# Attention stage: row sums on VectorE, f16 high parts on ScalarE, the constant row folded into the values

## The chip, the cores and the metric

The kernel runs on one core of a Trainium2 chip. The metric is the device time of one execution in microseconds (us); lower is better. The kernel before was timed three times.

## The reference

One decoder layer on 4096 rows of 512 features, with a context of 3202 rows. A linear attention with a convolution comes first, then the cross attention that this change is about, then a feed-forward part of width 2048, each on the layer-normed sum so far:

```
x = x + attn(layernorm(x))                       # linear attention + 3-tap convolution
kp = ctx @ Wk.T ; vp = ctx @ Wv.T + bv ; qp = layernorm(x) @ Wq.T + bq
probs = softmax(qp @ kp.T / sqrt(512))           # 4096 x 3202
x = x + (probs @ vp) @ Wo.T + bo
x = x + gelu(layernorm(x) @ bw1.T + b1) @ bw2.T + b2
```

The bias terms of the values and of the output are the same for every row, and each row of `probs` sums to 1. So `bv @ Wo.T + bo` is one constant row that can be added to the result, or to each value row before the product.

## The kernel before

The work runs in five stages: A (keys of the linear attention), B (its queries and the convolution), S (products of weights, and from the context the keys `kp` and values `vp`, with `Wq` and `Wo` folded in), C (cross attention), D (feed-forward). A product in nearly full precision is made of three f16 matmuls (`mm3`, lines 160 to 162): each operand is split into an f16 high part and an f16 low part (the rest), and high by high, high by low and low by high are added in one PSUM bank.

Stage C works on 8 blocks (`n`) of 512 queries. The 3202 keys are 25 tiles (`t`, `KT`) of 128, and 2 keys left over that go a way of their own (the tail). For a block, the scores lie transposed, keys on the partitions, 512 queries along the row, in `c_S[:, t, :]` (f32). For each block:

- TensorE's `scores(n)` makes 25 tiles of 12 matmuls; ScalarE copies each out of its bank with the key bias (line 981); VectorE keeps a running maximum over the tiles (line 1341). `turn_max` transposes the maximum, VectorE reduces it to one column per 128 queries, multiplies it into four diagonal matrices (line 1360), and `spread_max` (line 1719) multiplies these by ones, which puts each query's maximum on all partitions, in bank 7. VectorE copies that to SBUF (line 1366).
- VectorE subtracts it from tile t (line 1370), ScalarE takes the exponential in place (line 986), VectorE casts it to the f16 high part `c_ph` (line 1375) and subtracts for the low part `c_pl` (line 1377). High and low parts stand in rings of 5 (`RING`). GpSimd adds the exponentials up into `c_sum` (lines 797 and 800).
- TensorE's `pv(n, t)` multiplies tile t with the values, 12 matmuls into banks 0 to 3; it waits for the low part of tile t. `sums(n)` turns `c_sum` into row sums; VectorE takes the reciprocal and, bank by bank, scales the result and adds it to the residual `c_x` (line 1407). The constant row `attn_row` was added to `c_x` before by GpSimd (line 792).

The order on each engine is written out by hand, and each engine takes its instructions strictly in that order. TensorE goes, for block n: `pv` 0 to 20, `scores(n+1)`, `pv` 21, `turn_max`, `pv` 22, `spread_max`, `pv` 23, `sums`, `pv` 24, then `pv` 0 of block n+1. Ahead of `pv` 5 stand four small transposes for the tail (line 1753), behind `pv` 11 four tail matmuls (line 1764), ahead of `pv` 12 the 16 transposes of the next block's normed input (`tensor_turn`, line 225) into banks 4 to 7, which ScalarE (line 232, at its tile 19) and VectorE (line 237, at its tile 21) split into f16 parts.

VectorE goes through a block in steps: step t is the subtraction of tile t, then cast and low part of tile t-1. Between the steps stand other things: after step 5 the tail (lines 1387 to 1392), after step 8 the statistics of the next block's layer norm (lines 187 to 195), after step 11 its rstd and normed values (lines 201 to 214), after step 21 the low parts of the transposed input. Two blocks are one pass of a loop that runs three times; the last two blocks are written out behind it.

## Time and profile before

| | us |
|---|---|
| median of 3 runs | 2391.61 |
| lowest and highest | 2384.4 and 2391.63 |
| span of the profiled execution | 2386.9 |
| TensorE busy | 2226.3 (93%) |
| VectorE busy | 1637.9 (69%) |
| ScalarE busy | 694.0 (29%) |
| GpSimd busy | 698.2 (29%) |

The page gives no time for the profiled execution other than its span; it lies between the lowest and the highest run. Busy times are shares of the span. Matmuls are pipelined, so each shows some 0.38 us while a new one starts every 0.216 us, and a busy TensorE does not mean that it loses nothing. Instructions of VectorE overlap a little as well: what counts in a row of them is the time from start to start. Stage C lies between about 767 and 1924 us of the span.

### The profile page before, as it was taken

The numbers are of one execution on the slowest core, as the hardware profiler recorded it, in microseconds if no ns is written. First come the engines' busy times: TensorE is split into PE (matmuls) and PEld (weight loads), VectorE is DVE, ScalarE is ACT, GpSimd is POOL, SyncE is SP. The second block draws the span as 40 slices with busy tenths as digits, with TensorE's granted clock in tenths as the row PEclk, the third lists the DMA queues.
The fourth block names the chain that finished last, engine by engine and source line by source line (L and its number), as shares of the span: only waits on it lengthen the run. The fifth ranks groups of instructions, "written<-read, shape, count | busy, mean of one in ns | idle before, by whom it ended". The sixth has DMA issues, their size and how long they took to land.

```text
span 2386.9 us, 31097 instructions
## 1 busy us (share of the span) xinstructions
PE 2226.3 (93%) x11244; PEld 1070.0 (45%) x11244; DVE 1637.9 (69%) x2459; ACT 694.0 (29%) x1017; POOL 698.2 (29%) x469
## 2 busy tenths in 40 slices
PE   6787899898999989999999999999999999999998
PEld 3444444344545434444444444444444444444443
DVE  7887999998344295773948659295683965556663
ACT  3342233232233222222222223222222222323231
POOL 4666655643000042240413315042240421111110
PEclk9997999899999999999999999999999999999999
DMA  7433323442110000100001010010100210101000
GB/s 253 141 105 126 117 106 132 150 147 99 68 57 15 4 1 1 36 1 19 18 1 36 1 37 1 1 36 1 36 1 8 99 40 36 35 35 35 35 36 36
DMA packets 70334, 127.73 MB, mean 54 GB/s; under 512 B 5191, under 2 KB 30285, under 8 KB 69197
## 3 DMA queue, kind: packets, MB, share of 16 engines
q1 hardware_dynamic: 67772, 113.63, 13.8%
q0 software_dynamic: 1152, 8.39, 1.0%
q10 hardware_dynamic: 1296, 4.20, 0.4%
q8 instruction: 71, 1.16, 0.2%
q14 instruction: 43, 0.34, 0.0%
HBM read 88.39 MB, written 37.81 MB: 53 GB/s over the span
## 4 chain that ended last, share of the span: by engine, by line
PE 64%; DVE 19%; issue 7%; ACT 1%; DVEq 0%; ACTq 0%
PE bank L160 14%; PE bank L161 13%; PE bank L162 13%; PE bank L1813 9%; PE bank L1799 9%; DVE arena L1370 5%; DVE arena L1182 2%; DVE arena L1200 2%; PE bank L1613 1%; PE bank L225 1%; DVE arena L1375 1%; DVE arena L1205 1%; DVE stats L187 1%; DVE arena L1157 1%; DVE arena L1227 1%
## 5 line engine op out<-in xcount | busy, mean ns | idle before, releaser
L160 PE MATMUL bank<-arena 128*128 128x512 f16 (+1 forms) x2456 | 905.8, 374 | 91.1 <-DVE arena L1182 42.7
L161 PE MATMUL bank<-arena 128*128 128x512 f16 (+1 forms) x2456 | 904.7, 373 | 0.0
L162 PE MATMUL bank<-arena 128*128 128x512 f16 (+1 forms) x2456 | 902.4, 373 | 0.0
L160 PEld LDWEIGHTS bank<-arena 128*128 128x128 f16 x2456 | 241.3, 99 | 397.8 <-DVE arena L1377 74.6
L162 PEld LDWEIGHTS bank<-arena 128*128 128x128 f16 x2456 | 240.6, 99 | 283.5 <-issue 17.9
L1341 DVE TENSOR_TENSOR arena<-arena 128x512 f32<-128x512 f32 x184 | 134.0, 728 | 329.1 <-ACT arena L981 328.9
L161 PEld LDWEIGHTS bank<-arena 128*128 128x128 f16 x2456 | 240.6, 99 | 262.3 <-issue 16.1
L800 POOL TENSOR_TENSOR arena<-arena 128x512 f32<-128x512 f32 x184 | 256.9, 1396 | 316.1 <-ACT arena L986 315.4
L1370 DVE TENSOR_TENSOR arena<-arena 128x512 f32<-128x512 f32 x200 | 283.0, 1418 | 4.5 <-issue 4.2
L986 ACT ACTIVATE arena<-arena 128x512 f32<-128x512 f32 x200 | 125.9, 631 | 461.7 <-DVE arena L1370 460.6
L981 ACT ACTIVATE arena<-bank,key_bias 128x512 f32<-128x512 f32 x200 | 137.3, 686 | 363.3 <-PE bank L162 363.2
L1799 PE MATMUL bank<-arena 128*128 128x512 f16 x1024 | 239.1, 379 | 0.0
L1813 PE MATMUL bank<-arena 128*128 128x512 f16 x1024 | 238.0, 379 | 0.0
L1452 DVE CAST arena<-arena 128x512 f16<-128x512 f32 x128 | 69.8, 545 | 150.7 <-ACT arena L1031 150.7
L1031 ACT ACTIVATE arena<-bank,b_col,alpha 128x512 f32<-128x512 f32 x128 | 98.5, 777 | 251.5 <-PE bank L1813 236.2
L797 POOL TENSOR_TENSOR arena<-arena 128x512 f32<-128x512 f32 x8 | 10.5, 1314 | 515.1 <-PE bank L1736 448.2
L1377 DVE TENSOR_TENSOR arena<-arena 128x512 f16<-128x512 f32 x200 | 152.7, 763 | 6.8
L1813 PEld LDWEIGHTS bank<-arena 128*128 128x128 f16 x1024 | 100.1, 98 | 120.9 <-DVE arena L237 1.7
L1799 PEld LDWEIGHTS bank<-arena 128*128 128x128 f16 x1024 | 100.2, 98 | 119.3
L812 POOL TENSOR_TENSOR arena<-arena 128x512 f32<-128x512 f32 x32 | 48.9, 1556 | 334.8 <-DVE arena L214 321.2
L792 POOL TENSOR_TENSOR arena<-arena,attn_row 128x512 f32<-128x512 f32 x32 | 50.2, 1599 | 204.9 <-DVE tail_bias L1329 204.9
L1050 DVE SCALAR_TENSOR_TENSOR arena<-bank,arena 128x512 f32 (+4 forms) x63 | 41.2, 656 | 97.0 <-ACT arena L944 41.0
(167 smaller groups left out, 2161.0 us busy)
## 6 DMA issues: line engine op xcount, KB each, us to landing
arena<-x SPq DMA_DIRECT2D x32, 1024.0 KB, 7.1
x<-arena SPq DMA_DIRECT2D x16, 1024.0 KB, 4.3
arena<-ffn_w POOLq DMA_DIRECT2D x8, 1024.0 KB, 5.2
out<-arena SPq DMA_DIRECT2D x8, 1024.0 KB, 4.3
arena<-ctxT SPq DMA_DIRECT2D x6, 1024.0 KB, 5.1
arena<-xT_hi SPq DMA_DIRECT2D x8, 514.0 KB, 8.2
arena<-xT_lo SPq DMA_DIRECT2D x8, 514.0 KB, 9.2
arena<-cos SPq DMA_DIRECT2D x8, 512.0 KB, 4.1
```

The lines of the kernel that those rows point to most:

```text
L160: pe.matmul(out, w[0], x[0], start=first, stop=False)
L161: pe.matmul(out, w[0], x[1], start=False, stop=False)
L162: return pe.matmul(out, w[1], x[0], start=False, stop=last)
L800: nc.gpsimd.tensor_tensor(c_sum, c_sum, c_S[:, t, :], ALU.add).then_inc(c_add, 1)
L981: nc.scalar.activation(c_S[:, t, :], bank[4 + t % 3][:, :], ACT.Identity, bias=key_bias[:, t:t + 1]).then_inc(c_s, 1)
L986: nc.scalar.activation(c_S[:, t, :], c_S[:, t, :], ACT.Exp, scale=SCALE).then_inc(c_exp, 1)
L1031: nc.scalar.activation(d_g[t % 2], bank[4 + t % 4][:, :], ACT.Gelu, bias=b1_col[:, t:t + 1], scale=alpha1[:, t:t + 1]).then_inc(d_gelu, 1)
L1341: nc.vector.tensor_tensor(c_mx, c_mx, c_S[:, t, :], ALU.max).then_inc(c_max, 1)
L1370: nc.vector.tensor_tensor(c_S[:, t, :], c_S[:, t, :], c_mb, ALU.subtract).then_inc(c_sub, 1)
L1377: nc.vector.tensor_tensor(c_pl[t % RING], c_S[:, t, :], c_ph[t % RING], ALU.subtract).then_inc(c_lo, 1)
L1799: mm = pe.matmul(bank[q][:, :], g[:, t, q * P:(q + 1) * P], d_w2[:, t, :], start=t == 0 and h == 0, stop=t == HT - 1 and h == 1)
L1813: mm = pe.matmul(bank[4 + t % 4][:, :], d_w1[:, j, t * P:(t + 1) * P], d_xT[0][h][:, j, :], start=j == 0 and h == 0, stop=j == CT - 1 and ...
```

## The change

- **Row sums**: GpSimd's additions into `c_sum` go to VectorE (`total`). GpSimd has no instruction in stage C any more.
- **High parts**: the f16 high part of the exponentials is made by ScalarE, right behind the exponential (with a wait on its own result and on the ring), and no longer cast by VectorE.
- **Maximum**: `spread_max` multiplies the maximum's column, broadcast as the stationary operand, by the identity; the four diagonal products on VectorE are gone. The subtraction reads bank 7 directly, and the copy to SBUF is gone. Bank 7 is therefore taken through the whole block.
- **Transposes of the next input**: since bank 7 is taken, 12 of them go to banks 4 to 6 ahead of `pv` 12, and the last four into bank 4 ahead of `pv` 16, once VectorE has made the first low part. ScalarE takes its parts at tiles 17 and 21, VectorE after steps 18 and 22. At the end of stage S, four of the sixteen transposes likewise stand last.
- **End of a block**: banks 0 and 1 are still scaled and added by VectorE; banks 2 and 3 are scaled by ScalarE into `c_part` (`scaled`), and VectorE adds them to the residual (`add_parts`) one step later. Step 2 of a block stands between the two.
- **Constant row**: `attn_row` is added to the values in stage S: VectorE reads the bank, scales, adds the row and writes f32 (`add_row`); ScalarE makes the high part from that and VectorE the low part.

Two engines at one place of the program, each before and after. First VectorE at the turn from one block to the next (inside the loop), before: the four bank reads, then steps.

```order
L1407 SCALAR_TENSOR_TENSOR arena<-bank,arena 128x512 [waits c_out]
L1404 REGISTER_ALU
L1407 SCALAR_TENSOR_TENSOR arena<-bank,arena 128x512 [waits c_out]
L1407 SCALAR_TENSOR_TENSOR arena<-bank,arena 128x512 [waits c_pv]
L1370 TENSOR_TENSOR arena<-arena 128x512
L1374 REGISTER_ALU [waits c_exp]
L1375 CAST arena<-arena 128x512 [waits c_pv]
L1377 TENSOR_TENSOR arena<-arena 128x512 [waits c_hi]
L1370 TENSOR_TENSOR arena<-arena 128x512
L1374 REGISTER_ALU [waits c_exp]
L1375 CAST arena<-arena 128x512 [waits c_pv]
L1377 TENSOR_TENSOR arena<-arena 128x512 [waits c_hi]
```

The same place in the changed kernel: L1457 is the bank read, L1418 the subtraction, L1424 and L1427 the sums, L1431 the low part, L1463 the late additions.

```order
L1457 SCALAR_TENSOR_TENSOR arena<-bank,arena 128x512 [waits c_out]
L1456 REGISTER_ALU
L1457 SCALAR_TENSOR_TENSOR arena<-bank,arena 128x512 [waits c_out]
L1418 TENSOR_TENSOR arena<-arena,bank 128x512
L1424 TENSOR_TENSOR arena<-arena 128x512 [waits c_rs,c_exp]
L1431 TENSOR_TENSOR arena<-arena 128x512 [waits c_hi]
L1463 TENSOR_TENSOR arena<-arena 128x512 [waits c_fin]
L1463 TENSOR_TENSOR arena<-arena,attn_row 128x512 [waits c_fin]
L1418 TENSOR_TENSOR arena<-arena,bank 128x512
L1426 ISA [waits c_exp]
L1427 TENSOR_TENSOR arena<-arena 128x512 [waits c_add]
L1431 TENSOR_TENSOR arena<-arena 128x512 [waits c_hi]
```

Two bank reads are left; a step keeps three large instructions, a sum standing where the cast stood, and the wait on the ring (`c_pv`) is gone from it.

ScalarE at the same turn, before: the last score copy (L981), exponentials (L986), the tail's exponential (L1000), and the square root of the layer norm (L219).

```order
L981 ACTIVATE arena<-bank,key_bias 128x512 [waits c_add]
L986 ACTIVATE arena<-arena 128x512 [waits c_sub] x4
L999 ISA
L1000 ACTIVATE arena<-arena 128x8 [waits c_tstep]
L986 ACTIVATE arena<-arena 128x512 [waits c_sub] x5
L218 ISA
L219 ACT_TABLE_LOAD
L219 ACTIVATE sd<-ve 128x4 [waits c_ln_step]
L986 ACT_TABLE_LOAD
L986 ACTIVATE arena<-arena 128x512 [waits c_sub] x2
```

The same in the changed kernel: L1007 is the exponential, L1010 the high part, L1020 the scaling of banks 2 and 3.

```order
L1007 ACTIVATE arena<-arena 128x512 [waits c_sub]
L1010 ACTIVATE arena<-arena 128x512 [waits c_pv,c_exp]
L1007 ACTIVATE arena<-arena 128x512 [waits c_sub]
L1010 ACTIVATE arena<-arena 128x512 [waits c_pv,c_exp]
L1013 ISA
L1014 ISA [waits c_ri]
L1017 ISA [waits c_x2]
L1020 ACTIVATE arena<-bank,arena 128x512 [waits c_out]
L1020 ACTIVATE attn_row<-bank,arena 128x512 [waits c_pv]
L1007 ACTIVATE arena<-arena 128x512 [waits c_sub]
L1010 ACTIVATE arena<-arena 128x512 [waits c_pv,c_exp]
L1007 ACTIVATE arena<-arena 128x512 [waits c_sub]
```

Each exponential is followed by a high part, and the wait on the ring now stands on ScalarE; the two scalings stand ahead of the exponential of tile 2.

The diff, cut to its core:

```diff
+            def tensor_turn_three(self, pe, n, par):
+                for s in range(SUB):
+                    pe.wait_ge(self.xn_ready, HEAD + n * 4 + s + 1)
+                    for j in range(CT - 1):
+                        last = pe.transpose(bank[4 + j][:, s * P:(s + 1) * P],
+                                            self.xn[par][:, s, j * P:(j + 1) * P], ident[:, :])
+                last.then_inc(self.turned, 1)
+
+            def tensor_turn_rest(self, pe, n, par):
+                pe.wait_ge(self.lo, HEAD + n * 4 + 1)
+                j = CT - 1
+                for s in range(SUB):
+                    last = pe.transpose(bank[4][:, s * P:(s + 1) * P],
+                                        self.xn[par][:, s, j * P:(j + 1) * P], ident[:, :])
+                last.then_inc(self.turned_rest, 1)
...
+            def scalar_hi_rest(self, act, n, par):
+                act.wait_ge(self.turned_rest, HEAD + n + 1)
+                self.hi_of_bank(bank[4][:, :], par, CT - 1)
...
+        c_part = [c.f32(C), attn_row[:, :]]
...
-            def body_c(i, last):
-                for u in range(2):
-                    n = 2 * i + u
-                    pool.wait_ge(Cn.xn_ready, HEAD + 4 * n + 4)
-                    for t in range(SUB):
-                        nc.gpsimd.tensor_tensor(c_x[u][:, t, :], c_x[u][:, t, :], attn_row[:, :], ALU.add).then_inc(c_xb, 1)
-                    pool.wait_ge(c_rs, HEAD + n)
-                    for t in range(1, KT):
-                        pool.wait_ge(c_exp, HEAD + KT * n + t + 1)
-                        if t == 1:
-                            nc.gpsimd.tensor_tensor(c_sum, c_S[:, 0, :], c_S[:, 1, :], ALU.add).then_inc(c_add, 1)
-                        else:
-                            pool.wait_ge(c_add, HEAD + (KT - 1) * n + t - 1)
-                            nc.gpsimd.tensor_tensor(c_sum, c_sum, c_S[:, t, :], ALU.add).then_inc(c_add, 1)
...
@@ ScalarE @@
-                    act.wait_ge(s_vps, HEAD + 4 * n + q + 1)
+                    act.wait_ge(s_vadd, HEAD + 4 * n + q + 1)
                     nc.scalar.activation(vp[0][:, bass.ds(4 * n + q, 1), :].rearrange("p a c -> p (a c)"),
-                                         bank[4 + q % 2][:, :], ACT.Copy, scale=1 / WS).then_inc(s_vhi, 1)
+                                         s_v32[q % 2], ACT.Copy).then_inc(s_vhi, 1)
...
             def exp(n, t):
                 act.wait_ge(c_sub, HEAD + KT * n + t + 1)
                 nc.scalar.activation(c_S[:, t, :], c_S[:, t, :], ACT.Exp, scale=SCALE).then_inc(c_exp, 1)
+                act.wait_ge(c_exp, HEAD + KT * n + t + 1)
+                act.wait_ge(c_pv, HEAD + KT * n + t - RING + 1)
+                nc.scalar.activation(c_ph[t % RING], c_S[:, t, :], ACT.Copy).then_inc(c_hi, 1)
+
+            def scaled(n):
+                act.wait_ge(c_ri, HEAD + 2 * n + 2)
+                act.wait_ge(c_x2, HEAD + 4 * n)
+                for q in (2, 3):
+                    if q < SUB - 1:
+                        act.wait_ge(c_out, HEAD + (SUB - 1) * n + q + 1)
+                    else:
+                        act.wait_ge(c_pv, HEAD + KT * n + KT)
+                    nc.scalar.activation(c_part[q - 2], bank[q][:, :], ACT.Copy,
+                                         scale=c_rinv[:, q:q + 1]).then_inc(c_fin, 1)
...
-                        if t == 19:
+                        if t == 17:
...
-                            nxt.scalar_hi(act, nn, 0)
+                            nxt.scalar_hi_three(act, nn, 0)
+                        if t == 21:
+                            nxt.scalar_hi_rest(act, nn, 0)
                         exp(n, t)
...
                         exp(n + 1, 1)
+                    scaled(n)
@@ VectorE @@
-                for q in range(SUB):
-                    last_op = nc.vector.tensor_scalar(c_diag[:, q, :], ident[:, :], c_mcol[:, q:q + 1], None, ALU.mult)
-                last_op.then_inc(c_mstep, 1)
...
                 dve.wait_ge(c_mps, HEAD + n + 1)
-                nc.vector.tensor_copy(c_mb, bank[7][:, :]).then_inc(c_mbd, 1)
-                dve.wait_ge(c_mbd, HEAD + n + 1)
 
             def sub(t):
-                nc.vector.tensor_tensor(c_S[:, t, :], c_S[:, t, :], c_mb, ALU.subtract).then_inc(c_sub, 1)
-
-            def split(n, t):
+                nc.vector.tensor_tensor(c_S[:, t, :], c_S[:, t, :], bank[7][:, :], ALU.subtract).then_inc(c_sub, 1)
+
+            def total(n, t):
                 dve.wait_ge(c_exp, HEAD + KT * n + t + 1)
-                dve.wait_ge(c_pv, HEAD + KT * n + t - RING + 1)
-                nc.vector.tensor_copy(c_ph[t % RING], c_S[:, t, :]).then_inc(c_hi, 1)
+                if t == 1:
+                    dve.wait_ge(c_rs, HEAD + n)
+                    nc.vector.tensor_tensor(c_sum, c_S[:, 0, :], c_S[:, 1, :], ALU.add).then_inc(c_add, 2)
+                elif t > 1:
+                    dve.wait_ge(c_add, HEAD + 2 * ((KT - 1) * n + t - 1))
+                    nc.vector.tensor_tensor(c_sum, c_sum, c_S[:, t, :], ALU.add).then_inc(c_add, 2)
+
+            def low(n, t):
                 dve.wait_ge(c_hi, HEAD + KT * n + t + 1)
                 nc.vector.tensor_tensor(c_pl[t % RING], c_S[:, t, :], c_ph[t % RING], ALU.subtract).then_inc(c_lo, 1)
...
-                dve.wait_ge(c_xb, HEAD + 4 * n + 4)
-                for q in range(SUB):
-                    if q < SUB - 1:
-                        dve.wait_ge(c_out, HEAD + (SUB - 1) * n + q + 1)
-                    else:
-                        dve.wait_ge(c_pv, HEAD + KT * n + KT)
+                for q in range(2):
+                    dve.wait_ge(c_out, HEAD + (SUB - 1) * n + q + 1)
                     nc.vector.scalar_tensor_tensor(out=c_x[u][:, q, :], in0=bank[q][:, :], scalar=c_rinv[:, q:q + 1],
                                                    in1=c_x[u][:, q, :], op0=ALU.mult, op1=ALU.add).then_inc(c_x2, 1)
+
+            def add_parts(n, u):
+                for q in (2, 3):
+                    dve.wait_ge(c_fin, HEAD + 2 * n + q - 1)
+                    nc.vector.tensor_tensor(c_x[u][:, q, :], c_x[u][:, q, :], c_part[q - 2], ALU.add).then_inc(c_x2, 1)
+
+            def step(n, t):
+                if t < KT:
+                    sub(t)
+                total(n, t - 1)
+                low(n, t - 1)
...
-                    for t in range(2, KT + 1):
-                        if t < KT:
-                            sub(t)
-                        split(n, t - 1)
+                    for t in range(3, KT + 1):
+                        step(n, t)
...
-                        if t == 21:
-                            nxt.vector_lo(dve, nn, 0)
+                        if t == 18:
+                            nxt.vector_lo_three(dve, nn, 0)
+                        if t == 22:
+                            nxt.vector_lo_rest(dve, nn, 0)
                     if more:
                         maximum(n + 1)
                         first(n + 1)
                     finish(n, u)
+                    if more:
+                        step(n + 1, 2)
+                    add_parts(n, u)
@@ TensorE @@
             def spread_max(n):
-                pe_block.wait_ge(c_mstep, HEAD + 3 * n + 3)
+                pe_block.wait_ge(c_mstep, HEAD + 2 * n + 2)
                 for q in range(SUB):
-                    mm = pe.matmul(bank[7][:, q * P:(q + 1) * P], ones[:, :], c_diag[:, q, :], start=True, stop=True)
+                    mm = pe.matmul(bank[7][:, q * P:(q + 1) * P], c_mcol[:, q:q + 1].to_broadcast([P, P]), ident[:, :],
+                                   start=True, stop=True)
...
-                                Cn.tensor_turn(pe_block, n + 1, 0)
+                                Cn.tensor_turn_three(pe_block, n + 1, 0)
...
+                        if t == 16:
+                            if more:
+                                Cn.tensor_turn_rest(pe_block, n + 1, 0)
```

## Rows read from the trace of the kernel before

**Rows 1.** Timeline, TensorE: start us, us, engine line op out<-in xcount [idle before <-releaser]
```profile
840.96 0.61 PE L160 MATMUL bank<-arena 128*128 128x512 f16 x1 [3.44 <-DVE arena L1377]
...
879.59 1.97 PE L225 MATMUL bank<-ident,arena 128*128 128x128 f32 x16
...
982.75 0.38 PE L160 MATMUL bank<-arena 128*128 128x512 f16 x1
...
985.12 0.38 PE L162 MATMUL bank<-arena 128*128 128x512 f16 x1
...
996.30 0.60 PE L1753 MATMUL bank<-ident,arena 128*6 128x128 f32 x4
...
1007.07 0.39 PE L160 MATMUL bank<-arena 128*128 128x512 f16 x1 [1.90 <-DVE arena L1377]
...
1017.82 0.39 PE L160 MATMUL bank<-arena 128*128 128x512 f16 x1 [2.59 <-DVE arena L1377]
...
1022.20 1.03 PE L1764 MATMUL bank<-tail_v,arena 6*128 6x512 f16 x4
1023.17 1.96 PE L225 MATMUL bank<-ident,arena 128*128 128x128 f32 x16
...
1887.20 1.96 PE L225 MATMUL bank<-ident,arena 128*128 128x128 f32 x16
```

**Rows 2.** Windows: us, PE, PEld, DVE, ACT, POOL busy (x), clock, DMA share, GB/s
```profile
993.00:994.00 1.00, 1.00 (x6) 0.30 (x5) 1.00 (x2) 0.25 (x1) 0.60 (x1) 1.00 0.16 59
1018.00:1021.00 3.00, 3.00 (x9) 1.10 (x8) 2.97 (x4) 0.63 (x1) 1.63 (x2) 0.56 0.00 0
```

**Rows 3.** Timeline, VectorE, one block from value product 0 on
```profile
981.04 2.73 DVE L1407 SCALAR_TENSOR_TENSOR arena<-bank,arena 128x512 f32<-128x512 f32 x4 [0.24 <-PE bank L162]
...
985.35 1.76 DVE L1370 TENSOR_TENSOR arena<-arena 128x512 f32<-128x512 f32 x1
987.03 0.41 DVE L1375 CAST arena<-arena 128x512 f16<-128x512 f32 x1
987.48 0.69 DVE L1377 TENSOR_TENSOR arena<-arena 128x512 f16<-128x512 f32 x1
988.09 1.76 DVE L1370 TENSOR_TENSOR arena<-arena 128x512 f32<-128x512 f32 x1
...
993.56 1.24 DVE L1387 CAST arena<-arena 128x8 f16<-128x8 f32 x1
...
995.13 0.68 DVE L1370 TENSOR_TENSOR arena<-arena 128x512 f32<-128x512 f32 x1
995.73 0.42 DVE L1375 CAST arena<-arena 128x512 f16<-128x512 f32 x1
...
1002.27 2.47 DVE L187 BATCH_NORM_STATS2 stats<-arena 128x6 f32<-128x512 f32 x4
...
1005.27 0.68 DVE L1370 TENSOR_TENSOR arena<-arena 128x512 f32<-128x512 f32 x1
...
1012.32 0.17 DVE L201 RECIPROCAL r<-sd 128x4 f32<-128x4 f32 x1
...
1016.01 0.68 DVE L1370 TENSOR_TENSOR arena<-arena 128x512 f32<-128x512 f32 x1
```

**Rows 4.** Timeline, GpSimd, the same stretch
```profile
985.20 1.36 POOL L800 TENSOR_TENSOR arena<-arena 128x512 f32<-128x512 f32 x1 [3.46 <-ACT arena L986]
```

**Rows 5.** Groups by line, ScalarE: busy us, mean ns | idle before
```profile
L986 ACT ACTIVATE arena<-arena 128x512 f32<-128x512 f32 x200 | 125.9, 631 | 461.7 <-DVE arena L1370 460.6
...
L937 ACT ACTIVATE arena<-arena 128x512 f16<-128x512 f32 (+1 forms) x28 | 14.0, 574 | 0.0
```

**Rows 6.** Timeline, VectorE, behind the loop's branch
```profile
1129.55 0.69 DVE L1370 TENSOR_TENSOR arena<-arena 128x512 f32<-128x512 f32 x1 [2.14 <-issue]
```

**Rows 7.** Timeline, VectorE, between the first spread and value product 0
```profile
835.43 0.88 DVE L1360 TENSOR_SCALAR arena<-ident,arena 128x128 f32<-128x128 f32 x4
...
837.56 0.69 DVE L1366 COPY arena<-bank 128x512 f32<-128x512 f32 x1 [1.18 <-PE bank L1719]
```

More of the change, by code:

```diff
@@ L383, in build @@
         s_kb = s.f32(4)
+        s_v32 = [s.f32(C) for _ in range(2)]
         assert s.at <= raw_at
@@ L1287, in kprime_lo, with add_row @@
                             1 / WS).then_inc(s_klo, 1)
+            def add_row(out, src, row):
+                return nc.vector.scalar_tensor_tensor(out=out, in0=src, scalar=1 / WS, in1=row, op0=ALU.mult, op1=ALU.add)
             def vprime_lo(n, nt):
-                for q in range(nt):
-                    dve.wait_ge(s_vhi, HEAD + 4 * n + q + 1)
-                    tile = bass.ds(4 * n + q, 1)
-                    lo_part(vp[1][:, tile, :].rearrange("p a c -> p (a c)"), bank[4 + q % 2][:, :],
-                            vp[0][:, tile, :].rearrange("p a c -> p (a c)"), 1 / WS).then_inc(s_vlo, 1)
+                for q in range(nt + 1):
+                    if q < nt:
+                        dve.wait_ge(s_vps, HEAD + 4 * n + q + 1)
+                        dve.wait_ge(s_vlo, HEAD + 4 * n + q - 1)
+                        add_row(s_v32[q % 2], bank[4 + q % 2][:, :], attn_row[:, :]).then_inc(s_vadd, 1)
+                    if q > 0:
+                        dve.wait_ge(s_vhi, HEAD + 4 * n + q)
+                        tile = bass.ds(4 * n + q - 1, 1)
+                        nc.vector.tensor_tensor(vp[1][:, tile, :].rearrange("p a c -> p (a c)"), s_v32[(q - 1) % 2],
+                                                vp[0][:, tile, :].rearrange("p a c -> p (a c)"),
+                                                ALU.subtract).then_inc(s_vlo, 1)
             def bias(n, nt, sums=bank[6]):
@@ L1381, in first @@
                 sub(1)
-                split(n, 0)
+                low(n, 0)
             def tail(n):
@@ L1412, in _ @@
             first(0)
+            step(0, 2)
             def body_c(i, last):
@@ L1684, in _ @@
             mm.then_inc(s_tps, 1)
+            Cn.tensor_turn_rest(pe_block, 0, 0)
             def scores(n):
```

81 lines of the change are left out of this document (52 added, 29 removed).

## The prediction

> **What bounds the kernel now.** First the page: TensorE is busy 93% of the span, and the chain that ended last is mostly its matmuls, but it also names VectorE's subtraction at line 1370, so I looked at where TensorE stands still. Its timeline over one block of the attention stage [rows 1] gives the size of that. Value product (pv) 0 of a block starts at 982.75, its twelfth matmul at 985.12: eleven intervals of 0.2155 us, so a pv is 2.59 us. Twelve of them, the small transposes ahead of pv 5 (0.64 with the gap behind them) and the tail matmuls behind pv 11 (1023.17 - 1022.20 = 0.97) make 32.64, and the transposes of the next input should start at 1015.39. They start at 1023.17. The block loses 7.78 us there, and the two large waits shown in it (1.90 ahead of pv 8, 2.59 ahead of pv 11) name VectorE's low part. The rest of the loss is that each pv starts 2.74 instead of 2.59 after the last one, and that pv 11 runs slowly: the granted clock is 0.56 right behind the long wait, near the 1.2 GHz level, and 1.00 in the earlier window, at 2.4 GHz [rows 2].
>
> VectorE's timeline says why [rows 3]. A step is subtraction, cast and low part: 985.35 to 987.03 to 987.48 to 988.09, that is 1.68 + 0.45 + 0.61 = 2.74 us, more than a pv. The subtraction of 1.76 is twice and a half the 0.68 of the one at 995.13. The difference is GpSimd's addition [rows 4]: it runs from 985.20 to 986.56, and the subtraction issued at 985.35 ends 0.55 behind it. Where no addition runs, start to start is 0.60 (995.13 to 995.73). ScalarE has a single exponential of 0.63 per step [rows 5], so it is far from a bound.
>
> How much is lost in the whole stage: the transposes start at 879.59 in block 0 and at 1887.20 in block 7 [rows 1], 1007.61 us for seven blocks. The period of block 1 is 1023.17 - 879.59 = 143.58, and 143.58 - 7.78 = 135.80 without its loss. Seven of these are 950.6, so 57.0 us are lost. Block 0 takes 879.59 - 840.96 = 38.63 from pv 0 to the transposes, 6.0 over the 32.64. In all 63 us stand to be won, and hardly more: what is left is TensorE without a gap.
>
> **The change, part by part.**
>
> **A VectorE step.** The subtraction now has one input in a bank. The four bank reads at 981.04 last 2.73 together and one 0.74, so they start every 0.66 [rows 3]. The sum is an f32 addition from SBUF, 0.60 start to start where GpSimd rests, and the low part stays 0.61. Cast out, sum in: 0.66 + 0.60 + 0.61 = 1.87 us against 2.59 of a pv. VectorE then gains 0.72 per step instead of losing 0.15. The bounds of the new sum are 0.60 and, as the subtraction beside GpSimd, 1.68; I take 0.60, since nothing runs on GpSimd in this stage any more.
>
> **ScalarE.** Exponential 0.63, high part like line 937's f16 copies, whose mean is 0.574 with a short form among them [rows 5]; I take 0.62. With the wait on itself some 1.3 us per step, half of a pv. The sum and low part of tile t-1 come 1.9 us behind its subtraction or later, so VectorE finds both ready. ScalarE's two scalings at the turn take about 0.65 each.
>
> A rule speaks against this part: the Trainium skill, "ScalarE: Activation LUTs", section "Rules for kernel authors", gives simple elementwise work to VectorE, as the faster engine. The trace agrees on the speed: VectorE's cast is 0.41 [rows 3], ScalarE's f16 copy about 0.6 [rows 5]. Followed here, with the sums on VectorE too, the step would be 1.87 + 0.45 = 2.32 us, still below 2.59, but 0.27 of gain per step would not pay for the bursts below; the saving would be roughly half. The sum goes by the rows: the engine with room does it.
>
> **The walk through one block**, on the clock of [rows 1, 3], with VectorE behind the sums of the old block at 981.04. Two bank reads to 982.37, step 2 to 984.24 (pv 1 may start at 985.34), two additions of parts to 985.46. ScalarE scales banks 2 and 3 until about 983.7, when pv 0 has not yet reached bank 3, then makes exponential and high part of tile 2 until 985.0. Step 3 ends at 987.33; pv 2 wants it at 987.92, a lead of 0.6. Step 5: 991.07 against 993.09. The tail stands in the row at 993.56 and takes 1.57, of which 1.24 is a cast that waits for GpSimd; I take 0.8. Step 8 ends at 997.48 against 1001.49, a lead of 4.0. The layer norm's statistics cost 3.0 (1002.27 to 1005.27): step 9 at 1002.35 against 1004.08, lead 1.7. Step 11: 1006.09 against 1009.25. rstd and normed values cost 3.7 (1012.32 to 1016.01), about 0.8 of it again beside GpSimd: step 12 ends between 1010.8 and 1011.7, and pv 11 wants it at 1011.84. So TensorE does not wait at all, with 0.2 to 1.0 us to spare. That margin is the weak point: ten steps lie ahead of it, so a step above 1.9 to 2.0 us brings a wait back. All 57.0 us go, and of block 0's 6.0 some 1.6 stay that the slow clock costs behind its first wait (0.44 of 3 us is 1.3 [rows 2], and a little after it): 4.4.
>
> **The load under it.** The statistics need the next block's rows, and these are loaded into the buffer that is stored at the end of the block before. The load's traffic ends within 993 to 994 [rows 2], some 9.5 us behind the last bank read (983.77). The last addition of parts is at 985.5, so the rows lie there at about 995, and VectorE wants them at 997.5. Covered by 2.5 us.
>
> **The split transposes.** The four ahead of pv 16 need VectorE's first low part behind step 18, two steps ahead of what pv 16 needs. From pv 12 on VectorE has gained 1.4 us of transposes and 0.72 per step, and reaches that low part some 4 us early. Cost in a block: nothing. At the end of stage S they stand last, and scores 0 waits for high part (0.62), low part (0.61) and two handovers, 1.6 us; adding the row ahead of the high part lengthens the last handovers there, 0.6 more: -2.2. Inside stage S the extra 25 additions of 0.66 stand beside 12 matmuls (2.59) each and cost nothing.
>
> **Ahead of pv 0.** In block 0 the chain from maximum to first low part is bare: the diagonals (835.43 to 836.22, 0.79) and the copy (0.73 with its gap) go [rows 7], the high part costs 0.2 more: +1.3. In later blocks this lies under pv 23 and 24.
>
> **The loop's branch.** Behind a pass, VectorE stands 2.14 us for nothing but issue [rows 6]. There are two such back edges, and the lead behind them is only 0.6, so I leave both whole: -4.3. (The Trainium skill, "Runtime: NRT & Kernel Launch", section "Instruction fetch mechanics", has it that a taken branch outside the fetched window stops the engine for a fetch. The trace agrees with 2.14. By it ScalarE's branch costs as much, and lies beside VectorE's: the sum would be the same.)
>
> **Sum**: 57.0 + 4.4 + 1.3 - 2.2 - 4.3 = 56.2 us. The profiled span is 2386.9, which leaves 2330.7; the median of the runs lies 4.7 above that span, and I carry this over: 2391.6 - 56.2 = 2335.4, say 2335.
>
> **Rivals.**
>
> *The bursts still bite.* The step costs 2.2 instead of 1.87, by handovers that the walk left out or a slower read of bank 7. For: the margin is under 1 us, and bank and SBUF forms of this kernel do differ by 0.06. Against: no row has such a form above 0.74 alone. Then ten steps lose 3.3 us, less the margin 2.5 of waiting per block, and with a wait the slow clock comes back, 1 to 1.5: 8 x 3.5 = 28 us of the gain are gone, 2363.
>
> *Nothing gained.* The 1.68 of the subtraction is not GpSimd's doing but that of ScalarE, which now works twice as long. Then the step is 0.66 + 1.0 + 0.61 or more, near the old one, and the time within a few us of before, 2391. Against: the addition's end and the subtraction's fit to the tenth of a us [rows 3, 4].
>
> *Slower: the sum takes the old price, and the split transposes make it worse.* If a sum costs 1.68, a step is 2.95, longer than a pv, and VectorE never gets ahead. Then TensorE stands ahead of pv 16 until VectorE is through two more steps and a low part: 2 x 2.95 + 0.6 = 6.5 us, and steps 2 to 12 lose 0.2 each to before, 2.3. Eight blocks: 70 us, 2391.6 + 70 - 2 = 2460. It decides where the step passes 2.59, a sum of 1.32. For: two SBUF inputs are just what was slow. Against: the same as above, and the 0.60 of such forms alone.
>
> **How the numbers follow.** Forecast 0.71, bursts 0.20, nothing gained 0.04, slower 0.05. The forecast's own spread is 2328 (all 63 us won) to 2346. The range reaches up to the second case: 2327 to 2363. A measurement of this kernel can tell 0.3%, 7 us, from no change. Faster 0.91, same 0.04, slower 0.05.
>
> **What would show it.** In the profile after: the large VectorE instructions of a step at 0.6 to 0.75 with no form above 1; a period of 136 us between the transposes ahead of pv 12; no wait of TensorE ahead of pv 8 and pv 11 and a clock near 1.00 through the stage; GpSimd empty there; a short wait ahead of scores 0; waits behind the two back edges. Waits ahead of pv 11 alone mean the second case. A wait ahead of pv 16 (line 242) means the last, and a sum above 1 us the third or last.

## The result, and the profile after

The changed kernel takes 2332.42 us (median of 4 runs, 2329.95 to 2333.84), the one before 2391.07 in the same comparison (2384.4 to 2391.63). The ratio is 0.9759, with a 95% interval of 0.9745 to 0.9772. The profiled execution took 2329.95 and its span is 2328.3, 58.6 less than the 2386.9 of before; the medians differ by 58.65, so the two traces are set against each other as they are.

TensorE's timeline of the changed kernel, at the places of [rows 1]; line 242 is the split-off transposes, line 234 the twelve ahead of `pv` 12. Columns as there: start us, us, engine line op, shapes, count, idle before.

```profile
767.88 0.39 PE L160 MATMUL bank<-arena 128*128 128x512 f16 x1 [1.42 <-DVE arena L250]
...
841.69 0.60 PE L160 MATMUL bank<-arena 128*128 128x512 f16 x1 [2.90 <-DVE arena L1431]
...
876.70 1.53 PE L234 MATMUL bank<-ident,arena 128*128 128x128 f32 x12
...
1012.43 1.53 PE L234 MATMUL bank<-ident,arena 128*128 128x128 f32 x12
...
1116.14 0.39 PE L160 MATMUL bank<-arena 128*128 128x512 f16 x1 [0.39 <-issue]
...
1828.52 1.53 PE L234 MATMUL bank<-ident,arena 128*128 128x128 f32 x12
```

The period is 1012.43 - 876.70 = 135.73, where it was 143.58. Seven blocks take 1828.52 - 876.70 = 951.8 against 1007.6: 55.8 us of gain. Block 0 takes 876.70 - 841.69 = 35.0 from `pv` 0 to the transposes against 38.6: 3.6. `pv` 0 of block 0 starts 0.7 later than before, and what lies behind the transposes of block 7 is 0.1 longer. That makes the 58.6.

The waits of TensorE in the attention stage, grouped by line and releaser (us in total, times, longest), first in the kernel before from 870 us on, then in the changed one from 841 us on.

```profile
PE bank L160 <- DVE arena L1377: 34.2, 16, 2.6
PE bank L160 <- DVE arena L1407: 1.4, 2, 0.8
```

```profile
PE bank L160 <- DVE arena L1431: 2.9, 1, 2.9
PE bank L160 <- issue: 1.1, 2, 0.7
```

The sixteen waits for the low part are gone. The 2.9 is the wait ahead of `pv` 0 of block 0, and the two for "issue" are the loop's branch. The waits are 35.6 of 57 us that the blocks had lost; the rest was the slow clock behind them and a VectorE step longer than a `pv`, which no row calls a wait.

VectorE's timeline of the changed kernel over the block that begins at 979.86, to be read against [rows 3]: line 1418 is the subtraction out of the bank, 1427 the sum, 1431 the low part, 1441 the tail's cast, 188 the statistics, 202 the first instruction of rstd.

```profile
987.85 0.16 DVE L1441 CAST arena<-arena 128x8 f16<-128x8 f32 x1
...
988.34 0.68 DVE L1418 TENSOR_TENSOR arena<-arena,bank 128x512 f32<-128x512 f32 x1
...
993.75 2.46 DVE L188 BATCH_NORM_STATS2 stats<-arena 128x6 f32<-128x512 f32 x4
...
996.74 0.68 DVE L1418 TENSOR_TENSOR arena<-arena,bank 128x512 f32<-128x512 f32 x1
...
1002.23 0.17 DVE L202 RECIPROCAL r<-sd 128x4 f32<-128x4 f32 x1
...
1005.05 0.68 DVE L1418 TENSOR_TENSOR arena<-arena,bank 128x512 f32<-128x512 f32 x1
1005.65 0.68 DVE L1427 TENSOR_TENSOR arena<-arena 128x512 f32<-128x512 f32 x1
1006.25 0.68 DVE L1431 TENSOR_TENSOR arena<-arena 128x512 f16<-128x512 f32 x1
1006.86 0.68 DVE L1418 TENSOR_TENSOR arena<-arena,bank 128x512 f32<-128x512 f32 x1
```

A step is 1005.05 to 1006.86, 1.8 us, and all three instructions start 0.60 apart. The tail's cast, 1.24 before, shows 0.16, and the tail lasts 0.49 (987.85 to 988.34). The low part that `pv` 11 wants is done by 1006.9. `pv` 11 starts at 1008.78 by the same timeline's matmuls, without a wait: 1.9 us to spare. (Three of the expectations below say 2.1 for this lead.)

The busy times of the page, for the table of before: TensorE 2209.8 (95%), VectorE 1473.4 (63%), ScalarE 822.6 (35%), GpSimd 381.0 (16%). VectorE is 164 us less busy although it has taken on the sums. The page's group of its subtraction says where most of that comes from, first before, then after (busy us, mean ns, idle before):

```profile
L1370 DVE TENSOR_TENSOR arena<-arena 128x512 f32<-128x512 f32 x200 | 283.0, 1418 | 4.5 <-issue 4.2
```

```profile
L1418 DVE TENSOR_TENSOR arena<-arena,bank 128x512 f32<-128x512 f32 x200 | 134.8, 677 | 19.9 <-PE bank L1785 17.3
```

The time that VectorE stood blocked in it had been counted as busy.

Windows of the changed kernel (us; busy time and count of TensorE, its weight loads, VectorE, ScalarE, GpSimd; clock; DMA share; GB/s): the 3 us behind the wait in block 0, the 3 after them, and one whole period.

```profile
841.69:844.69 3.00, 3.00 (x8) 1.07 (x9) 3.00 (x6) 2.21 (x4) 0.00 (x0) 0.50 0.02 5
844.69:847.69 3.00, 3.00 (x11) 1.20 (x10) 3.00 (x6) 2.09 (x5) 0.00 (x0) 0.68 0.00 0
```

```profile
880.00:1012.43 132.43, 132.43 (x656) 61.88 (x654) 70.71 (x132) 51.18 (x81) 0.00 (x0) 1.00 0.04 17
```

The clock is 1.00, the 2.4 GHz level, over the whole period, and GpSimd is empty in it. Behind the wait of block 0 it is 0.50, which is 1.2 GHz, and then 0.68. These two windows lose 0.50 x 3 and 0.32 x 3, 2.5 us; block 0 still takes 2.4 over its 32.64.

### The profile page after: what moved, and what is told of

It reads as the page before. It is cut to its first block, busy times and chain, and to the rows that moved or that the text cites. A ratio compares the mean times of both kernels' runs of the same rounds, so it can differ in the third digit from the quotient of the medians.

```text
span 2328.3 us, 30928 instructions
## 1 busy us (share of the span) xinstructions
PE 2209.8 (95%) x11244; PEld 1075.5 (46%) x11244; DVE 1473.4 (63%) x2437; ACT 822.6 (35%) x1233; POOL 381.0 (16%) x245
## 4 chain that ended last, share of the span: by engine, by line
PE 75%; DVE 9%; issue 5%; ACT 1%; DMA 0%; DVEq 0%; SPq 0%; ACTq 0%
PE bank L160 17%; PE bank L161 17%; PE bank L162 17%; PE bank L1888 9%; PE bank L1874 9%; DVE arena L1237 2%; DVE arena L1219 2%; PE bank L1678 1%; DVE arena L1242 1%; DVE arena L1264 1%; DVE arena L1198 1%; DVE arena L1194 1%; DVE arena L1272 1%; ACT arena L930 1%; PE bank L234 1%
## 5 line engine op out<-in xcount | busy, mean ns | idle before, releaser
L1394 DVE TENSOR_TENSOR arena<-arena 128x512 f32<-128x512 f32 x184 | 127.4, 692 | 349.6 <-ACT arena L1002 349.6
L833 POOL TENSOR_TENSOR arena<-arena 128x512 f32<-128x512 f32 x32 | 48.7, 1549 | 1634.2 <-DMA arena<-b 1313.3
L1007 ACT ACTIVATE arena<-arena 128x512 f32<-128x512 f32 x200 | 124.9, 625 | 135.3 <-DVE arena L1418 135.2
L1431 DVE TENSOR_TENSOR arena<-arena 128x512 f16<-128x512 f32 x200 | 136.8, 684 | 36.3 <-ACT arena L1010 35.4
L1010 ACT ACTIVATE arena<-arena 128x512 f16<-128x512 f32 x200 | 126.0, 630 | 84.7 <-PE bank L162 79.2
L1418 DVE TENSOR_TENSOR arena<-arena,bank 128x512 f32<-128x512 f32 x200 | 134.8, 677 | 19.9 <-PE bank L1785 17.3
L1427 DVE TENSOR_TENSOR arena<-arena 128x512 f32<-128x512 f32 x184 | 125.5, 682 | 2.7 <-ACT arena L1007 2.7
L1519 DVE TENSOR_TENSOR arena<-arena 128x512 f16<-128x512 f32 x128 | 103.7, 810 | 4.4
L250 DVE TENSOR_TENSOR arena<-bank,arena 128x512 f16<-128x512 f32 x96 | 60.2, 680 | 29.6 <-ACT arena L247 29.2
```

Source lines behind the costliest of these rows:

```text
L1007: nc.scalar.activation(c_S[:, t, :], c_S[:, t, :], ACT.Exp, scale=SCALE).then_inc(c_exp, 1)
L1010: nc.scalar.activation(c_ph[t % RING], c_S[:, t, :], ACT.Copy).then_inc(c_hi, 1)
L1394: nc.vector.tensor_tensor(c_mx, c_mx, c_S[:, t, :], ALU.max).then_inc(c_max, 1)
L1418: nc.vector.tensor_tensor(c_S[:, t, :], c_S[:, t, :], bank[7][:, :], ALU.subtract).then_inc(c_sub, 1)
L1427: nc.vector.tensor_tensor(c_sum, c_sum, c_S[:, t, :], ALU.add).then_inc(c_add, 2)
L1431: nc.vector.tensor_tensor(c_pl[t % RING], c_S[:, t, :], c_ph[t % RING], ALU.subtract).then_inc(c_lo, 1)
```

## The experiments

Each kernel ran in three rounds against the kernel before on the same chip. Two theories stood against each other. The first: VectorE's long instructions are GpSimd's doing, and all of the gain comes from taking GpSimd's additions out of the stage. The second: they come from elsewhere (ScalarE, or the value of the bank read as such), and the other parts of the change (bank reads, high part on ScalarE) brought part of the gain on their own.

**The kernel before, without GpSimd's additions.** The row sums and the constant row are left out (`c_sum` holds ones, so the output is not the layer's). Everything else stays as before, the cast on VectorE, the diagonals and the copy too.

```diff
-   for t in range(1, KT): ... nc.gpsimd.tensor_tensor(c_sum, ..., ALU.add)   # and the constant row
+   nc.gpsimd.memset(c_sum, 1.0)                                            # once
```

> The kernel before, with GpSimd's row sums and its addition of the constant row left out of the attention stage (c_sum holds ones); cast and subtraction stay on VectorE, reading SBUF. Theory (the subtraction waits for GpSimd's addition, all else is fast enough): the subtraction falls from 1.75 to 0.68, a step is 0.60 + 0.45 + 0.61 = 1.66, TensorE no longer waits ahead of pv 8 and pv 11, and the time is that of the changed kernel within its measurement, 2331 to 2338. Rival 1 (the cast on VectorE is what costs): a gain under a third, 2370 or more. Rival 2 (ScalarE's access slows the subtraction, not GpSimd's): the subtraction stays above 1.5 and the time at 2391.

Measured: 2335.23 us (2334.87 to 2335.85), ratio 0.9771 [0.9755, 0.9788]. VectorE's timeline of this kernel, one step: line 1351 is the subtraction, with both inputs in SBUF.

```profile
984.37 0.68 DVE L1351 TENSOR_TENSOR arena<-arena 128x512 f32<-128x512 f32 x1
...
986.04 0.68 DVE L1351 TENSOR_TENSOR arena<-arena 128x512 f32<-128x512 f32 x1
```

The subtraction of 1.76 is 0.68 with no other edit than GpSimd's silence, a step is 1.67, and 56 of the 59 us are there. Together with the next run this shows the cause. What this kernel is spared are the sums, which the whole change has to put somewhere. It has two waits of TensorE for a low part left in the seven blocks, of 1.32 and 1.93, both behind the loop's branch.

**The changed kernel, with an idle addition on GpSimd for each tile.** It writes to a buffer that nobody reads, from two constant tensors, at the pace of the exponentials.

```diff
+   for t in range(1, KT):
+       pool.wait_ge(c_exp, HEAD + KT * n + t + 1)
...
+       nc.gpsimd.tensor_tensor(junk3, ones3, ident3, ALU.add)
```

> The changed kernel with idle work for GpSimd: per tile, once its exponential is done, one 128x512 addition of two SBUF inputs into a scratch row that nobody reads. Theory (two-input SBUF instructions of VectorE and GpSimd exclude each other): the sum and the low part grow, together by 0.7 to 1.1 us, the subtraction, which has one input in a bank, stays at 0.68; a step is 2.5 to 2.9 and the time 2360 to 2450, the upper end with TensorE waiting ahead of pv 16. Rival 1 (GpSimd only slowed the old subtraction): sum and low part stay at 0.69, 2332. Rival 2 (any reading of SBUF is shared): the subtraction grows too.

Measured: 2392.46 us (2391.74 to 2392.93), ratio 1.0008 [0.9999, 1.0018]: the whole gain is gone. Groups by line over the attention stage of this kernel (busy us, mean ns, idle before); line 1435 is the subtraction out of the bank, 1444 the sum, 1448 the low part, 839 the idle addition.

```profile
L839 POOL TENSOR_TENSOR junk<-ones,ident 128x512 f16<-128x512 f32 x165 | 241.9, 1466 | 755.3 <-ACT arena L1024 754.7
L1448 DVE TENSOR_TENSOR arena<-arena 128x512 f16<-128x512 f32 x171 | 182.9, 1069 | 5.3 <-ACT arena L1027 5.3
L1444 DVE TENSOR_TENSOR arena<-arena 128x512 f32<-128x512 f32 x158 | 145.8, 923 | 0.0
...
L1435 DVE TENSOR_TENSOR arena<-arena,bank 128x512 f32<-128x512 f32 x171 | 115.1, 677 | 16.8 <-PE bank L1802 16.2 <-issue 0.6
```

The two forms with both inputs in SBUF are lengthened; the one with an input in a bank keeps its 677 ns. Its own timelines show how: first VectorE, then GpSimd.

```profile
1023.87 0.68 DVE L1435 TENSOR_TENSOR arena<-arena,bank 128x512 f32<-128x512 f32 x1
1024.46 1.17 DVE L1444 TENSOR_TENSOR arena<-arena 128x512 f32<-128x512 f32 x1
1025.55 1.75 DVE L1448 TENSOR_TENSOR arena<-arena 128x512 f16<-128x512 f32 x1
```

```profile
1023.56 1.52 POOL L839 TENSOR_TENSOR junk<-ones,ident 128x512 f16<-128x512 f32 x1 [3.98 <-ACT arena L1024]
1025.36 1.39 POOL L839 TENSOR_TENSOR junk<-ones,ident 128x512 f16<-128x512 f32 x1 [0.28 <-ACT arena L1024]
```

GpSimd's first addition ends at 1025.08 and its second at 1026.75; the sum ends at 1025.63 and the low part at 1027.30, each 0.55 behind. The subtraction at 1023.87 lies wholly inside the first addition and is untouched. An instruction whose result nobody reads takes back the whole gain, so the price is not in any buffer or semaphore of the sum, but in the two engines working side by side. The two forms together have grown by 0.6 us (923 and 1069 ns for some 683 each), just under the 0.7 to 1.1 expected. TensorE's waits in this kernel:

```profile
PE bank L165 <- DVE arena L1448: 36.0, 36, 1.9
PE bank L247 <- DVE arena L255: 7.8, 7, 1.1
```

The second line is the wait ahead of `pv` 16, the place that the prediction's slower case had named. It is there once in a block, at 1.1 and not at 6.5, since a sum costs 0.92 and not 1.68.

**The same with four idle additions per block.** They follow the layer norm's normed values, at about tile 12, instead of one for each tile.

> The changed kernel with four idle GpSimd additions per block, at the place where the constant row used to be added (once the normed values are there, about tile 12). Theory: they hold VectorE up by up to 1.1 us each, 3 to 4 us, behind the point of least lead; the lead is 2.1 us at pv 11 and grows by 0.8 per step, so TensorE waits 0 to 1 us per block: 2332 to 2341. Rival (every us of VectorE counts): 2355 or more.

Measured: 2334.87 us (2331.3 to 2335.55), ratio 0.9763 [0.9747, 0.978]; the period is 135.83, the changed kernel's within 0.1. The four additions, from 1009.54 to 1015.85, lengthen four VectorE instructions by 3.4 us in all, and in this block all of it vanishes in VectorE's lead; in the two blocks behind a branch TensorE waits 0.35 and 0.23. So it is not the presence of collisions that counts. Whether it is their number or their place, behind the point of least lead, this run does not separate: it changed both.

**The changed kernel's sums on GpSimd and casts on VectorE again.** The bank reads, the scalings on ScalarE and the folded row stay. The four diagonals stay away too. It asks whether what is left of the change, the bank read above all, would have done.

```diff
-   act.wait_ge(...); nc.scalar.activation(c_ph[t % RING], c_S[:, t, :], ACT.Copy)
-   nc.vector.tensor_tensor(c_sum, c_sum, c_S[:, t, :], ALU.add)
+   nc.vector.tensor_copy(c_ph[t % RING], c_S[:, t, :])
+   nc.gpsimd.tensor_tensor(c_sum, c_sum, c_S[:, t, :], ALU.add)
```

> The changed kernel with the row sums back on GpSimd and the high parts cast by VectorE; the subtraction reads the bank, as in the change. Theory (two-input SBUF work of GpSimd and of VectorE exclude each other, whichever instruction it meets): the subtraction stays at 0.68, but the cast or the low part behind it takes the wait in its place, a step averages 2.3 to 2.7, and the time is 2365 to 2390. Rival (the bank read frees VectorE from GpSimd): a step of 1.66 to 1.8 and 2332 to 2338.

Measured: 2366.2 us (2362.28 to 2370.53), ratio 0.9906 [0.9889, 0.9922]. VectorE's timeline of this kernel, then GpSimd's: line 1434 is the subtraction, 1442 the cast, 1444 the low part, 838 the sum.

```profile
984.88 0.68 DVE L1434 TENSOR_TENSOR arena<-arena,bank 128x512 f32<-128x512 f32 x1
985.48 0.90 DVE L1442 CAST arena<-arena 128x512 f16<-128x512 f32 x1
986.41 1.78 DVE L1444 TENSOR_TENSOR arena<-arena 128x512 f16<-128x512 f32 x1
```

```profile
984.72 1.37 POOL L838 TENSOR_TENSOR arena<-arena 128x512 f32<-128x512 f32 x1 [1.97 <-ACT arena L1025]
986.38 1.26 POOL L838 TENSOR_TENSOR arena<-arena 128x512 f32<-128x512 f32 x1 [0.29 <-ACT arena L1025]
```

GpSimd no longer stops the subtraction, and the wait moves on to the next instruction that it can stop: the low part takes 1.78, and now even the cast, with a single input, 0.90 instead of 0.41. So the bank read, with what stays around it, gives 24 of the 59 us; the share of the bank read by itself was not measured. With GpSimd silent it is worth nothing in time, as the next run shows.

**The changed kernel, with the maximum copied to SBUF again.** Bank 7 is then free, and all 16 transposes stand at one place again.

```diff
+   nc.vector.tensor_copy(c_mx, bank[7][:, :])
-   nc.vector.tensor_tensor(c_S[:, t, :], c_S[:, t, :], bank[7][:, :], ALU.subtract)
+   nc.vector.tensor_tensor(c_S[:, t, :], c_S[:, t, :], c_mx, ALU.subtract)
```

> The changed kernel without its part on bank 7: the maximum is copied to SBUF and subtracted from there, and the 16 transposes stand in one place again. Theory: with GpSimd idle a subtraction takes 0.60 start to start either way; the copy lies under pv 23 and 24 except in block 0, where it costs 0.7, and the transposes ahead of scores 0 save 1.5: 2330 to 2334, no change that can be measured. Rival (bank reads matter by themselves): 10 us or more slower.

Measured: 2331.41 us (2325.73 to 2332.55), ratio 0.9746 [0.973, 0.9762], the same as the changed kernel. The wait ahead of the first `pv` 0 is 3.6 instead of 2.9, and the one ahead of scores 0 is gone. Splitting the transposes cost nothing in the loop, and reading the bank gained nothing.

**The kernel before, with the high part on ScalarE and nothing else.**

```diff
-   nc.vector.tensor_copy(c_ph[t % RING], c_S[:, t, :]).then_inc(c_hi, 1)
+   act.wait_ge(...); nc.scalar.activation(c_ph[t % RING], c_S[:, t, :], ACT.Copy).then_inc(c_hi, 1)
```

> The kernel before with one part of the change: the f16 high part made by ScalarE behind the exponential; GpSimd keeps the sums. Theory: the subtraction stays at 1.75, a step is 1.68 + 0.61 = 2.29; ten steps gain 3.0 us, the bursts between them cost 8.3 less 0.6 of transposes; TensorE still waits some 4.4 us before pv 11 and 1.3 for the slow clock, against 7.8 before: 2 us per block, 2374 (2360 to 2385). Rival 1 (the cast is what costs, since 2.29 is already under a pv of 2.59): nearly the whole gain, 2340 or less.

Measured: 2350.96 us (2347.62 to 2352.63), ratio 0.9836 [0.9819, 0.9852]. This is a miss: 23 us faster than the 2374 worked out, outside its range. VectorE's timeline of this kernel (line 1373 is the subtraction, 1377 the low part):

```profile
984.16 0.68 DVE L1373 TENSOR_TENSOR arena<-arena 128x512 f32<-128x512 f32 x1
984.99 1.53 DVE L1377 TENSOR_TENSOR arena<-arena 128x512 f16<-128x512 f32 x1 [0.15 <-ACT arena L989]
986.45 1.75 DVE L1373 TENSOR_TENSOR arena<-arena 128x512 f32<-128x512 f32 x1
...
988.72 0.68 DVE L1373 TENSOR_TENSOR arena<-arena 128x512 f32<-128x512 f32 x1
...
992.57 0.68 DVE L1373 TENSOR_TENSOR arena<-arena 128x512 f32<-128x512 f32 x1
...
993.77 0.68 DVE L1373 TENSOR_TENSOR arena<-arena 128x512 f32<-128x512 f32 x1
```

Beside GpSimd a step is 2.28 (984.16 to 986.45, and 2.27 to 988.72), as long as worked out, though not as the expectation had it: the subtraction pays in one step (1.75), and in the next the low part does (1.53). But the step right behind each burst of other work is 1.20 (992.57 to 993.77). GpSimd's sum waits for an exponential, and the exponential for a subtraction, so while VectorE is away on a burst GpSimd catches up and is idle as the next step begins (here its additions end at 992.21 and the next starts at 994.07). The ten steps from 982.96 on take 20.2 us, 2.02 each: three of 1.20, six of 2.28 and one of 2.96. The block then has one wait, of 1.84 ahead of `pv` 11, instead of two, a clock of 1.00 in the 2 us behind it, where 1.3 us for a slow one had been priced, and its period is 1016.61 - 878.86 = 137.75. What had been left out is that the collision is not in every step, though it stands in [rows 3]: the subtractions at 995.13, 1005.27 and 1016.01, each behind a burst, are of 0.68. The run also shows what the cast's move alone is worth: 40 of the 59 us, with GpSimd still adding, and 16 more than the run with the bank read. So GpSimd's silence is enough for nearly the whole gain, but two thirds of it can be had without. The shares (56, 40 and 24) are not parts of one sum: each change only has to carry VectorE's lead past the bursts.

**The changed kernel, with the cast on VectorE.** The rule that the prediction weighed, followed.

```diff
-   act.wait_ge(...); nc.scalar.activation(c_ph[t % RING], c_S[:, t, :], ACT.Copy).then_inc(c_hi, 1)
+   dve.wait_ge(...); nc.vector.tensor_copy(c_ph[t % RING], c_S[:, t, :]).then_inc(c_hi, 1)
```

> The changed kernel with the high part cast by VectorE again, sums on VectorE too: four large instructions in a step, 0.60 + 0.60 + 0.45 + 0.60 = 2.25. Theory of the lead: VectorE is 2.1 us early at pv 11 in the changed kernel; ten steps cost 4.5 more, so TensorE waits 2.4 us per block, and if the slow clock comes with it 3.7: 2351 to 2362. Rival (a step below 2.59 is enough): 2332 to 2336.

Measured: 2354.77 us (2351.29 to 2358.56), ratio 0.9848 [0.9831, 0.9864]: 22 us slower than the changed kernel. VectorE's timeline of this kernel, one step (line 1415 is the subtraction, 1429 the cast), and behind it TensorE's waits:

```profile
997.70 0.68 DVE L1415 TENSOR_TENSOR arena<-arena,bank 128x512 f32<-128x512 f32 x1
...
998.90 0.42 DVE L1429 CAST arena<-arena 128x512 f16<-128x512 f32 x1
...
999.97 0.68 DVE L1415 TENSOR_TENSOR arena<-arena,bank 128x512 f32<-128x512 f32 x1
```

```profile
PE bank L160 <- DVE arena L1431: 19.8, 17, 1.7
```

A step is 2.27 with no instruction lengthened at all, shorter than a `pv`, and TensorE waits 17 times in seven blocks: 0.92 ahead of `pv` 8 and 1.68 ahead of `pv` 11 in each, and three times more. Three bursts of work stand in a block, and only what the steps gain ahead of them can pay for them.

**The changed kernel, with one small VectorE instruction more in each step.**

```diff
+   nc.vector.tensor_scalar(junk[...128 columns], ident[:, :], 1.5, None, ALU.mult)
```

> The changed kernel with one idle 128x128 instruction of VectorE added to each step, about 0.2 us start to start by the diagonal products of before. Theory of the lead: ten steps cost 2.0 us and VectorE is 2.1 us early at pv 11, so TensorE just does not wait: 2332 to 2337. Rival (TensorE follows VectorE's load): 0.2 x 10 x 8, 2348.

Measured: 2333.89 us (2333.49 to 2336.52), ratio 0.9767 [0.9751, 0.9784], within 2 us of the changed kernel. The instruction costs 0.14 from start to start and not 0.2, so ten steps spend 1.4 of the 1.9 us of lead. The step is 1.94 (994.70 to 996.64), and only one `pv` of the seven blocks waits for VectorE, by 0.20, behind the first branch. So the point at which waits come back lies between 1.94 and 2.27 us per step, the latter being the run before this one.

## Why the prediction was right, point by point

**What bounds the kernel.** Right: the 57 us were lost by VectorE's steps, and these were lengthened by GpSimd. The first run shows it with GpSimd silent, the second with nothing but GpSimd added. Rival "nothing gained" falls with these two: ScalarE does the same work in the changed kernel and in the second run, and only the added GpSimd instruction slows the forms. Rival "slower" falls with the result itself, where a sum takes 0.68.

**The step.** 1.80 for the 1.87 worked out. The term that was off is the bank read, taken as 0.66 from the four scalings out of the banks [rows 3]; the subtraction out of a bank starts the next one 0.60 later, like a form from SBUF. The scalings do keep 0.66 in the changed kernel. Both forms read a bank, so it is not the bank by itself that costs the 0.06.

**The walk through a block.** The right outcome, with a margin that was too small: 1.9 us at `pv` 11 where 0.2 to 1.0 was said. The last burst took 2.8 (1002.23 to 1005.05), its cheaper price, so the 1.0 is what it stands against. Ten steps at 0.07 less add 0.7 and the tail, 0.49 for 0.8, adds 0.3; `pv` 11 comes 0.2 earlier. The tail and the last burst had been given part of their old price as a reserve, though GpSimd, which made it, was leaving the stage. The statistics took their 3.0 without a wait for the load. "A step above 1.9 to 2.0 brings waits back" stood on that margin: 1.94 brought none ahead of `pv` 11.

**Seven blocks.** 55.8 for 57.0 - 4.3 = 52.7. A period without its branch is 135.73 for 135.80, so this term was right. The two passes with a branch take 0.85 longer, 1.7 in all for 4.3: this is the term that was mis-sized, by 2.6 the largest error of the sum. VectorE's row behind the branch in the changed kernel:

```profile
1119.66 0.69 DVE L1418 TENSOR_TENSOR arena<-arena,bank 128x512 f32<-128x512 f32 x1 [1.40 <-issue]
```

The stall is 1.40 and not 2.14 [rows 6]. The prediction gave it to the end of the path whole, though its own walk has step 2 ahead of the branch, so that VectorE enters the stall one tile further on than in the kernel before. At the first branch it still reaches TensorE a little. TensorE first stops by itself: its matmul at 1116.14 starts 0.76 behind the one before, for 0.22, which costs 0.54. Then `pv` 2 starts 0.28 late, at 1121.61, right behind the end of the low part that it wants (1121.55):

```profile
1120.86 0.69 DVE L1431 TENSOR_TENSOR arena<-arena 128x512 f16<-128x512 f32 x1
```

```profile
1121.61 0.39 PE L160 MATMUL bank<-arena 128*128 128x512 f16 x1
```

At the second branch all of the 0.84 is TensorE's own stop, at 1388.73. Why VectorE's stall itself became shorter, no run tells.

**Block 0.** 3.6 for 4.4. The slow clock behind its first wait costs 2.5 and not 1.6: it was read from 3 us at 0.56 [rows 2], and here 3 us at 0.50 are followed by 3 at 0.68. The stretch that the prediction read ended too early.

**Ahead of `pv` 0 and at the end of stage S.** -0.7 for 1.3 - 2.2 = -0.9. The wait ahead of scores 0 is 1.42, for 1.6.

**The split transposes.** Nothing in a block, as said: the period is 135.73 with them split and 135.73 with all 16 at one place.

**The sum.** The gain is 2.4 above the 56.2 by errors that partly cancel: the branch 2.6 and the period 0.5 too pessimistic, `pv` 0 and stage S 0.2, block 0 too optimistic by 0.8, and 0.1 behind the blocks. The 4.7 from the span to the median came out as 4.1. That 2335 lies 3 us from 2332 is in this part luck; that nearly the whole loss of the blocks goes is not.

**The bursts still bite.** As a mechanism this rival is real, and the run with the cast on VectorE is it: 2.27 per step give 2355, where the rival's 2.2 was priced at 2363. The waiting was right (2.6 us per block for 2.5, though with the margin 1 us wider and the step 0.07 longer). The slow clock was not: the granted clock is 1.00 in the 3 us behind the wait of 1.68, as it is in the 2 and 3 us behind waits of 1.84 and 1.94 in two other runs, while behind the 2.59 of before it was 0.56 [rows 2] and behind the 2.90 of block 0 it is 0.50. And block 0 loses nothing (34.99 from `pv` 0 to the transposes, for 35.01), so seven blocks pay and not eight. For the cast on VectorE the prediction had a step of 2.32 and "roughly half" of the saving: it is 36 of 59, some 60%. And for a step lengthened by GpSimd, the walk with one fixed step was the wrong tool, as the miss above shows (2374 said, 2351 measured): there three of ten steps run free.

**The slower case.** It named the right place (line 242): the wait is there in the run with idle additions. Its point of decision, a step of 2.59, was not tested, since no run with the split transposes has a mean step clearly above it. The run with idle additions has a step of about 2.4 (0.60 + 0.84 + 0.99, from the means of its groups less the 0.08 that a row overlaps), below that point, already waits 1.1 there once in a block, and is no faster than before: 1.0008, with an interval of 0.9999 to 1.0018.

## What to carry to other kernels

Before an engine's long instructions are shortened, look at what ran beside them: when one form shows two durations, 0.68 and 1.76 here, set the ends of the longer ones against the ends of the other engine's instructions. Work moved off the engine that paces to a "free" one can cost more than it saves: with the cast on VectorE in both, VectorE doing the 192 sums itself was 11 us faster than GpSimd doing them for it (2354.8 and 2366.2). And price the pacing engine not by its step alone but by the bursts that its lead must pay: here 1.94 us per step were as good as 1.80 within 2 us, and 2.27 cost 22 us, both below the 2.59 that TensorE needs.

## What was not expected of the hardware

- A VectorE instruction with two inputs in SBUF does its work only behind GpSimd's addition: it ends 0.55 us behind it, at 1.75 us instead of 0.68. The Trainium skill, "SBUF — State Buffer", section "SBUF: two separate sides", says that the two engines share a pair of ports which one of them holds for a whole instruction while the other is blocked, and counts a VectorE instruction with two SBUF inputs among those that need it, against a GpSimd instruction that reads SBUF, as these additions do. The rows of the two runs with a GpSimd instruction for each tile agree, and so does the bank form's 677 ns beside 165 additions.
- Size is no protection: the tail's cast of 128 x 8 elements takes 1.24 us beside GpSimd and 0.16 without it.
- A single-input cast of 128 x 512 from f32 to f16 waits as well: 0.90 for 0.41, mean 612 ns over the stage. In the rows of the run with the bank read it ends at 986.38, 0.29 behind the addition (984.72 + 1.37 = 986.09). Two-input forms end 0.55 behind, the tail's cast 0.04 (994.80 in [rows 3], with the addition below): each time 0.13 less than the instruction takes undisturbed (0.41, 0.68, 0.17). So all three do their whole work behind the addition, and what they pay depends on how early in it they are issued.
- A single input in SBUF is not by itself what waits: the layer norm's statistics read 128 x 512 in f32 and take 2.47 for four at 1002.27 [rows 3], with the second addition below beside the first two of them, and 2.46 in the changed kernel with GpSimd silent. What sets the cast apart (it writes the full width, and takes 0.45 from start to start where a statistics instruction takes about 0.6) no run here separates.

```profile
993.40 1.36 POOL L800 TENSOR_TENSOR arena<-arena 128x512 f32<-128x512 f32 x1 [1.37 <-ACT arena L986]
...
1002.11 1.37 POOL L800 TENSOR_TENSOR arena<-arena 128x512 f32<-128x512 f32 x1 [1.37 <-ACT arena L986]
```

- A subtraction with an input in a bank costs the same 0.60 from start to start as one from SBUF.
